# Attention on one core: the norm of the sequence five ahead moved from behind the ninth to behind the fifth maximum pass

## The edit

The two instructions of the norm, with their waits for the root and for the transpose of the sequence before, are issued behind pass 5 instead of pass 9. All else stays in its order.

```diff
                     if is_seq(n + 5):
                         ln_stats(v, chain, rows(store, (n + 5) * QT, QT), stats, moments, stats_done)
                     units(3, 5)
+                    if is_seq(n + 5):
+                        v.wait_ge(rstd_done, n + 6)
+                        if is_seq(n + 4):
+                            v.wait_ge(t_pe, n + 5)
+                        ln_apply(v, rows(store, (n + 5) * QT, QT), moments, rstd, xn).then_inc(xn_done, 1)
                     if not rel and is_seq(n - 2):
                         add_guarded(n - 2)
...
                     units(7, 9)
-                    if is_seq(n + 5):
-                        v.wait_ge(rstd_done, n + 6)
-                        if is_seq(n + 4):
-                            v.wait_ge(t_pe, n + 5)
-                        ln_apply(v, rows(store, (n + 5) * QT, QT), moments, rstd, xn).then_inc(xn_done, 1)
                     units(9, 12)
```

## The computation

```python
def _ln(x, w, b):
    m = x.mean(-1, keepdims=True)
    v = ((x - m) ** 2).mean(-1, keepdims=True)
    return (x - m) * jax.lax.rsqrt(v + 1e-06) * w + b
...
q = sh(xn @ Wq.T + bq)
k = sh(xn @ Wk.T + bk)
v = sh(xn @ Wv.T + bv)
scores = jnp.einsum('bhqd,bhkd->bhqk', q, k)
rel = jnp.einsum('bhqd,ld->bhql', q + u[None, :, None, :], r)
scores = (scores + _rel_shift(rel, S, S)) * HEAD_DIM ** (-0.5)
mask = jnp.arange(S)[None, :] > jnp.arange(S)[:, None]
scores = jnp.where(mask[None, None], NEG, scores)
p = jax.nn.softmax(scores, axis=-1)
ctx = jnp.einsum('bhqk,bhkd->bhqd', p, v).transpose(0, 2, 1, 3).reshape(B, S, D_MODEL)
return ctx @ Wo.T + bo
```

## The kernel as it stood

| | before |
|---|---|
| time, median of 3 runs | 6182.86 us (6177.51 to 6191.35) |
| the profiled execution: its time / its span | 6190.3 us / 6188.5 us |
| TensorE (PE) busy | 5556.4 us, 90% |
| VectorE (DVE) busy | 4189.1 us, 68% |
| ScalarE (ACT) busy | 2812.6 us, 45% |
| GpSimd (POOL) busy | 2250.4 us, 36% |
| maximum passes (L362) | 1920, 690 ns each |

### Its profile

The page is one execution under the profiler, slowest core; times in us unless marked ns, Lnnn a source line. Parts: engine busy times, 40 slices in busy tenths (PEclk is TensorE's granted clock), DMA queues, the critical chain, the costliest instruction groups (busy, mean ns, idle before and its releaser), DMA issues. The chain is left out here.

```text
span 6188.5 us, 120583 instructions
## 1 busy us (share of the span) xinstructions
PE 5556.4 (90%) x37438; PEld 3444.4 (56%) x37453; DVE 4189.1 (68%) x9588; ACT 2812.6 (45%) x4608; POOL 2250.4 (36%) x3177
## 2 busy tenths in 40 slices
PE   7997999999998799879988999879988879995677
PEld 5664444444443577547764677447754446644564
DVE  6785666666665788458863788358855866677764
ACT  4553222222222355535554455535555655543444
POOL 5661000000000566236641666246632532253312
PEclk9998999999999899989999999989999989997899
DMA  4332232223223566136530666046520000000002
GB/s 133 106 104 98 97 98 95 95 98 98 94 96 91 149 160 157 40 86 160 157 102 18 160 159 158 9 118 159 157 71 5 0 7 0 0 1 4 0 2 63
DMA packets 526330, 527.02 MB, mean 85 GB/s; under 512 B 55698, under 2 KB 436705, under 8 KB 503780
## 3 DMA queue, kind: packets, MB, share of 16 engines
q1 hardware_dynamic: 517684, 517.90, 30.0%
q10 hardware_dynamic: 8320, 5.25, 0.4%
HBM read 337.88 MB, written 185.07 MB: 85 GB/s over the span
## 5 line engine op out<-in xcount | busy, mean ns | idle before, releaser
L362 DVE TENSOR_REDUCE a_mx<-a_unit 128x2 f32<-128x512 f32 (+1 forms) x1920 | 1291.0, 690 | 413.8 <-PE a_unit L564 407.6
L468 ACT ACTIVATE a_prob<-a_slot 128x1536 f32<-128x1536 f32 x640 | 928.5, 1451 | 643.4 <-PE a_slot L587 505.5
L562 PE MATMUL a_unit<-a_sk,a_sq 96*128 96x256 bf16 (+3 forms) x5120 | 744.9, 249 | 80.3 <-DMA a_sk<-a_kscratch 43.7
L1177 ACT ACTIVATE f_silu<-f_pG 128x512 f32<-128x512 f32 x528 | 314.7, 597 | 937.1 <-PE f_pG L1252 923.1
L564 PE MATMUL a_unit<-a_maskq,identb 128*128 128x256 bf16 (+1 forms) x1920 | 601.7, 313 | 0.0
L1119 DVE TENSOR_TENSOR f_gated<-f_spread,f_silu 128x512 f32<-128x512 f32 x512 | 354.5, 692 | 352.9 <-ACT f_silu L1177 308.7
L1229 PE MATMUL f_pO<-f_hidden,f_wd 128*128 128x512 f32 x1056 | 545.9, 599 | 14.5 <-DVE f_hidden L1121 14.1
L1252 PE MATMUL f_pG<-f_xnT,f_wg 128*128 128x512 f32 x1056 | 542.1, 595 | 0.0
L1256 PE MATMUL f_pU<-f_xnT,f_wu 128*128 128x512 f32 x1056 | 540.7, 594 | 0.0
L562 PEld LDWEIGHTS a_unit<-a_sk,a_sq 96*128 96x128 bf16 (+1 forms) x5120 | 383.7, 98 | 279.4 <-DVE a_mx L362 155.4
L306 POOL TENSOR_SCALAR_AFFINE_SELECT a_prob<-a_prob 128x512 f32<-128x512 f32 x480 | 309.5, 645 | 579.7 <-ACT a_prob L468 564.1
(11 more groups left out here) (413 smaller groups left out, 11144.1 us busy)
## 6 DMA issues: line engine op xcount, KB each, us to landing
f_spread<-f_scratch SPq DMA_DIRECT2D x1024, 128.0 KB, 2.9
a_sq<-a_qscratch SPq DMA_DIRECT2D x128, 768.0 KB, 5.8
a_sk<-a_kscratch SPq DMA_DIRECT2D x160, 384.0 KB, 6.6
a_qscratch<-a_parts SPq DMA_DIRECT2D x288, 192.0 KB, 2.2
a_qscratch<-a_parts SPq DMA_DIRECT2D x288, 128.0 KB, 2.2
a_kscratch<-a_parts SPq DMA_DIRECT2D x160, 192.0 KB, 2.4
a_kscratch<-a_parts SPq DMA_DIRECT2D x160, 128.0 KB, 2.2
a_qscratch<-a_parts SPq DMA_DIRECT2D x288, 64.0 KB, 1.8
```

The costliest lines, as they stand in the source:

```text
L362: v.tensor_reduce(dst, src, op=ALU.max, axis=AX.X, negate=True).then_inc(red_done, 1)
L468: act.activation(prob[gr % 2][:, :], slot[:, :], ACT.Exp, scale=SCALE).then_inc(exp_done, 1)
L562: pe.matmul(bank[:, at * wide:(at + 1) * wide], q, sk[b][0:KM, gr * GH + h, 0:wide], start=(at == 0), stop=False)
L1177: act.activation(silu[c % 2][:, :], pG[c % 2][:, :], ACT.Silu).then_inc(silu_done, 1)
```

## Measured

Change in run time: +0.86%.

The changed kernel took 6235.84 us (median of 4 runs, 6232.16 to 6244.02) against 6183.49 us for the kernel before: ratio 1.0086, interval 1.0068 to 1.0103, 52 us slower. The range of the prediction ended at 6222 us.

A forecast was written before the change was run, and what follows sets the result against it. The prediction took TensorE to bound the steady step of one sequence, about 15.2 us, in both attentions. Its terms, +20 +5 -7 = +18 us, gave 6201 us, range 6186 to 6222 us.

The forecast's parts named there:

- +20 us for the first attention: First attention: both TensorE waits grow by about 0.8 us, no wait shrinks at the norm's old place; 25 steps, +20 us.
- +5 us for the steady steps of the layers: Second attention, four layers: 0.63 us of slack against a 0.7 to 0.9 us norm; 0 to +20 us, +5 taken.
- -7 us for their fills: Fills of the second attention: nine of 12 waits for the norm perhaps shrink by some 0.75 us each, up to -7 us.
- TensorE waits for VectorE in the middle of the step, and the norm comes ahead of that wait: First attention, mid-step: TensorE waits 0.27 us for a maximum pass and 0.36 us at the context's transpose; norm precedes both.
- a second wait, for the transpose of the normalised context: First attention: the context's transpose stood 0.36 us for VectorE; this wait was to grow by about 0.8 us.
- The wait of the first attention might be absorbed further down the step: First attention: VectorE comes earlier to passes 10 to 12, leaving only the fills' gain, 6176 us; no separate chance given.

## Review

### Why the prediction was wrong

The main cause of the slowdown is that VectorE now has two jobs, the norm and the guarded add, between maximum passes 5 and 6 of the first attention, and TensorE can't fill the next bank until pass 6 is done. TensorE's waits for these passes rose from 0.8 us to 39.7 us over that attention, and the attention became 36.1 us longer. With the norm left in its new place and the guarded add moved to the norm's old one, the matmul behind pass 6 no longer waited, most steps were 15.0 to 15.7 us, and the kernel took 6199.9 us instead of 6235.8 us. With the norm moved in the four layers alone it took 6197.5 us, against 6185.1 us for the kernel before on the same chip: 12 of the 52 us come from the layers, the rest from the first attention.

The forecast was +20 us for the first attention, +5 us for the steady steps of the layers and -7 us for their fills, 18 us in all. It failed in two terms: the first was about half of what came, and the fills had the wrong sign.

- *TensorE waits for VectorE in the middle of the step, and the norm comes ahead of that wait:* right for the maximum passes, where the wait appeared as foreseen. The prediction named a second wait, for the transpose of the normalised context, which was to grow as well. It did not: the matmuls stood 1.2 us in all for it before and not at all after.
- *The wait grows by 0.8 us a step, 20 us in all:* this term was mis-sized. The 23 steps behind the fill took 388.1 us against 349.7 us before, 38.4 us more. Three parts make that up. The norm by itself is 0.80 us a step, as foreseen: with the norm behind the guarded add instead of ahead of it, TensorE stood 0.80 us, the step was 15.98 us for 15.18 us, and the 23 steps took 17.7 us more than before.
- The second part was left out. The norm ahead of the guarded add pushed that add into GpSimd's selects: the comparison took 866 ns on average for 415 ns, and in 17 of the 23 steps the last addition took 0.73 to 0.84 us, where it had taken 0.54 to 0.68 us. TensorE stood about 1.38 us in the other six steps and 1.7 us in these; 0.27 us came back at its wait for the selects, which shrank from 0.48 to 0.21 us. That gives 1.38 - 0.27 = 1.11 and 1.71 - 0.27 = 1.44 us against steps that grew by 16.31 - 15.18 = 1.13 and 16.62 - 15.18 = 1.44 us. In the kernel with this order in which no step fell to the lower clock (the transposes issued a second time in the wait), the 23 steps took 13.8 us more than with the norm behind the add. The prediction took the other instructions of the add at their old lengths.
- The third part was left out too. After six of the stands TensorE's granted clock fell to about 0.53, for some 3.6 us; such a step took 17.65 us instead of 16.31 us, 1.3 us more. With the transposes issued a second time in the wait, so that TensorE stood 1.2 us at most, no step fell to the lower clock, and the same 23 steps took 381.2 us instead of 388.1 us, 6.9 us less. 17.7 + 13.8 + 6.9 = 38.4 us.
- *The steady steps of the four layers have 0.63 us of slack and lose at most 0.2 us each:* the steady step was 15.19 us before and after, no loss at all; the +5 us did not come.
- *The fills of the layers gain up to 7 us, as the norm no longer follows the rotated terms:* this is the other step that failed. TensorE's waits for the norm in the layers did shrink, by 15.5 us (from 62.0 us in 12 waits to 46.5 us in 4). But its waits for the key rows that come by DMA rose from 37.4 to 53.9 us, and it now waited 8.9 us in 8 places for the rotated terms, which the norm had been put ahead of. The first dozen steps of the four layers took 9.4 us more instead of 7 us less. What is saved at one wait is met again at the next. Why the key rows came later was not tested.
- *The wait of the first attention might be absorbed further down the step:* it was not. VectorE did come early to later passes and stood longer for TensorE's units there (87.8 us instead of 65.2 us between 80 and 480 us of the program), but TensorE, which sets the step, had nothing to win by that.

The Trainium skill, "TensorE: Matmul & The Clock Gate", section "HAM oscillation — how this bites in real kernels", describes a kernel in which a wait for DMA between two bursts of matmuls puts the clock back to the lower level each time. The trace agrees that a stand of TensorE can be followed by the lower clock, but here it was not so each time: six of the 23 stands were. A stand of 1.38 us was followed by it in one step, and one of 1.71 us was not in another, so the length of the stand alone did not decide it.

### What to carry to other kernels

Before a job is moved between two deliveries that another engine waits for, add up everything that already stands between them: two jobs of which each alone cost TensorE's matmuls next to nothing there can together become a wait. Price the neighbours again at their new starts, since a push of 0.9 us may set them against another engine's work; here that added some 0.3 to 0.6 us to the 0.8 us that the moved job cost by itself. An instruction that moves off a place where nobody waits gives nothing back.

### What the runs showed of the hardware

The same comparison of VectorE, of a tile in SBUF with itself, took 0.42 us when it started 0.09 us ahead of GpSimd's select, which then took 0.82 us for 0.63 us. It took 0.87 us when it started 0.05 us behind one, and ended 0.29 us after that select. So the second to start is held up by the first, and an order changed by a tenth of a microsecond decides which engine pays. The Trainium skill, "SBUF — State Buffer", section "SBUF: two separate sides", says that the pair of ports that VectorE and GpSimd share is an exclusive lock, held for the whole instruction by whichever starts first, and that an instruction of VectorE with two inputs in SBUF takes part in it against an instruction of GpSimd that reads SBUF. The traces agree in who pays. The delays, 0.45 us and 0.19 us, are shorter than what the first still had to run (0.58 us and 0.33 us), so a full stop until the other's end is not what these durations show.

The norm shows a like thing in the layers. These are rows of the kernel before, then of the changed one:

```profile
2266.33 1.65 POOL L332 TENSOR_TENSOR a_rest<-a_f32s,a_parts 128x768 f32<-128x768 f32 x1
2266.47 1.85 DVE L67 TENSOR_SCALAR a_xn<-h_store,a_moments,a_rstd 128x128 f32 x2
```

```profile
2268.98 0.92 DVE L67 TENSOR_SCALAR a_xn<-h_store,a_moments,a_rstd 128x128 f32 x2
2269.09 0.73 POOL L306 TENSOR_SCALAR_AFFINE_SELECT a_prob<-a_prob 128x512 f32<-128x512 f32 x1 [1.10 <-ACT a_prob L468]
```

At its old place the norm met GpSimd's subtraction of 1.65 us and its pair took 1.85 us; at the new place the pair took 0.92 us, and no tile took over 0.77 us. VectorE's busy time fell from 4189.1 to 4082.0 us over the program, 107 us less, while the kernel became 52 us slower: the engine that was relieved was not the one that set the end.
